# Recurrent calls in the drain steps of a convolution pipeline, placed one or two steps behind the calls that they need

**Profile.** The page is one execution under the profiler, slowest core; times in us unless marked ns, Lnnn a source line. Parts: engine busy times, 40 slices in busy tenths (PEclk is TensorE's granted clock), DMA queues, the critical chain, the costliest instruction groups (busy, mean ns, idle before and its releaser), DMA issues. The chain is left out here.

```text
span 1766.0 us, 21955 instructions
## 1 busy us (share of the span) xinstructions
PE 1350.1 (76%) x7148; PEld 972.3 (55%) x7148; DVE 1070.4 (61%) x2344; ACT 760.4 (43%) x1511; POOL 891.4 (50%) x685
## 2 busy tenths in 40 slices
PE   3489999998679984865898954787783069999993
PEld 2356666665434543544566644676673047777672
DVE  4789999995379955988233323888985113323231
ACT  0257777775467742325332323454443024343430
POOL 6756666665232220000578860005365727777877
PEclk9889999999898886986899986998895579999997
DMA  7831111111001115920455531011121135554422
GB/s 64 59 62 49 50 51 45 44 48 48 1 1 60 48 60 102 168 35 17 100 99 83 99 46 48 13 48 60 50 66 53 56 83 83 84 85 72 71 44 25
DMA packets 178463, 105.09 MB, mean 60 GB/s; under 512 B 50853, under 2 KB 166850, under 8 KB 178370
## 3 DMA queue, kind: packets, MB, share of 16 engines
q1 hardware_dynamic: 137922, 74.17, 17.5%
q0 software_dynamic: 40448, 29.78, 14.4%
HBM read 58.60 MB, written 48.12 MB: 60 GB/s over the span
## 5 line engine op out<-in xcount | busy, mean ns | idle before, releaser
L2400 POOL DMA_INDIRECT out_dram<-mo_yo,mo_ids x160 | 250.2, 1564 | 95.5 <-issue 51.0
L259 DVE SCALAR_TENSOR_TENSOR cnx_y<-top_hT,tok_cw,cnx_y 128x1012 f32<-128x1012 f32 (+2 forms) x192 | 252.9, 1356 | 4.9
L1919 POOL DMA_INDIRECT table<-att_rows,att_sloti x128 | 128.8, 1006 | 222.1 <-DVE att_rows L2132 184.0
L2415 ACT ACTIVATE mo_hs<-mo_psh,mo_b 128x512 f32<-128x512 f32 x160 | 110.0, 687 | 188.9 <-PE mo_psh L2467 188.9
L2467 PE MATMUL mo_psh<-mo_xT,mo_w 128*128 128x512 f32 x320 | 147.9, 606 | 9.6 <-DVE mo_gw L2424 4.5
L2478 PE MATMUL mo_pso<-mo_w,mo_hs 128*128 128x128 f32 x1280 | 149.6, 275 | 1.3 <-DVE mo_yo L2435 1.3
L1549 POOL DMA_INDIRECT moe_xg<-xrows,top_idx x64 | 62.1, 970 | 174.5 <-POOLq L42 151.2
L475 PE MATMUL cnx_ps<-cnx_yn,tok_w 128*128 128x512 f32 x256 | 129.6, 630 | 23.8 <-DVE cnx_yn L269 23.8
L2478 PEld LDWEIGHTS mo_pso<-mo_w,mo_hs 128*128 128x128 f32 x1280 | 146.2, 192 | 1.9 <-DVE mo_yo L2435 1.5
L492 PE MATMUL cnx_ps<-cnx_gl,cnx_w2s 128*128 128x256 f32 x512 | 138.5, 397 | 3.6 <-DVE top_hT L289 3.6
L2431 DVE TENSOR_TENSOR mo_yo<-mo_pso,mo_b 128x512 f32<-128x512 f32 x40 | 27.7, 692 | 185.3 <-DMA out_dram<-mo_yo,mo_ids 155.1
(11 more groups left out here) (399 smaller groups left out, 2948.9 us busy)
## 6 DMA issues: line engine op xcount, KB each, us to landing
cnx_inv<-inv SPq DMA_DIRECT2D x32, 512.0 KB, 3.7
table<-sel_empty SPq DMA_DIRECT2D x8, 1370.0 KB, 25.1
mo_xg<-table SPq DMA_DIRECT2D x40, 274.0 KB, 3.2
moe_w<-L_ffn_w_dram SPq DMA_DIRECT2D x32, 256.0 KB, 3.1
ybuf<-cnx_gl SPq DMA_DIRECT2D x8, 512.0 KB, 3.2
xrows<-cnx_gl SPq DMA_DIRECT2D x8, 512.0 KB, 3.3
att_h<-ybuf SPq DMA_DIRECT2D x8, 512.0 KB, 5.0
out_dram<-att_h SPq DMA_DIRECT2D x8, 512.0 KB, 3.1
```

Of the source, the lines that this page charges most:

```text
L259: last = dve.scalar_tensor_tensor(dst[:, :, a:b], src[:, :, a + o:b + o], w["cw"][:, n // NU, t:t + 1], dst[:, :, a:b], ALU.mult, ALU.add)
L1919: pool.indirect_dma_start(table, bass.IndirectOffsetOnAxis(ap=sloti[:, m % 2, q, t:t + 1], axis=0), rows_out[:, m % 2, t, :], None).then_i ...
L2400: pool.indirect_dma_start(out, bass.IndirectOffsetOnAxis(ap=ids[:, i, t:t + 1], axis=0), yo[:, p.u, t, :], None, bounds_check=T - 1, oob_i ...
L2415: act.activation(hs[:, p.u, m, :], psh[:, m, :], ACT.Gelu, bias=b1[:, p.e, m:m + 1])\
```

**Old kernel.**

- median of 3 runs: 1762.92 us (1759.77 to 1763.61)
- profiled execution: 1767.71 us, span 1766.0 us
- TensorE busy: 1350.1 us (76%)
- VectorE busy: 1070.4 us (61%)
- ScalarE busy: 760.4 us (43%)
- GpSimd busy: 891.4 us (50%)
- VectorE taps, L259: 252.9 us in 192 instructions
- TensorE first widening, L475: 129.6 us busy, 23.8 us idle before

**Computes.**

```python
# convolution block, x: [tokens, 128], four times
h = conv(x, cw, width 7, per channel) + cb
h = layernorm(h) * lg + lb
h = gelu(h @ W1 + B1)                      # 256 wide
h = w * (h * norm(h over time) / mean(norm)) + b + h
x = x + (h @ W2 + B2)
# recurrent block
r = layernorm(x)
g, v = split(layernorm(r) @ W_in.T)
v = conv(v, conv_w, width 5) + conv_b
states = scan(Lambda, v @ Bn.T)            # complex, over time
x = x + (gelu(g) * real(states @ Cc.T)) @ W_out.T + b_out + r
```

**Change tried.** The recurrent calls in the drain steps move to other steps, and some to the start of `rest()`. The calls, their operands and the drain steps of the convolutions are the same.

| call | step before | step after |
|---|---|---|
| ScalarE by_tokens(0) (copies unit 0 by tokens) | +1 | +1 |
| VectorE input_stats(0) | +1 | +2 |
| ScalarE deviations1(0) | +2 | +3 |
| VectorE input_factors(0), input_norm(0) | +2 | +4 |
| ScalarE by_tokens(1) | +3 | +3 |
| VectorE input_stats(1) | +4 | +4, behind input_norm(0) |
| ScalarE deviations1(1) | +5 | +5 |
| TensorE norm_by_channels(0) | +4 | +5 |
| ScalarE norm_by_channels(0), with_norm(0) | +4, +5 | +6 |
| VectorE input_factors(1), input_norm(1) | +5 | +6, rest |
| TensorE widen(0), inputs(0), by_tokens(2) | +5, +6, +6 | rest |
| ScalarE widened(0), gate(0) | +6 | rest |

Steps are counted from NALL.

```diff
 ScalarE
             if n == NALL + 1:
                 act.wait_ge(s_eps, 1)
                 by_tokens(0)
-            if n == NALL + 2:
+            if n == NALL + 3:
                 deviations1(0)
-            if n == NALL + 3:
                 by_tokens(1)
-            if n == NALL + 4:
-                norm_by_channels(0)
             if n == NALL + 5:
-                with_norm(0)
                 deviations1(1)
             if n == NALL + 6:
-                widened(0)
-                gate(0)
+                norm_by_channels(0)
+                with_norm(0)
 
         def rest():
+            widened(0)
+            gate(0)
             for n in range(2, LAST):
                 step(n, n - 1, n - 3, n - 4)
 VectorE
         def early(n):
-            if n == NALL + 1:
+            if n == NALL + 2:
                 input_stats(0)
-            if n == NALL + 2:
+            if n == NALL + 4:
                 input_factors(0)
                 input_norm(0)
-            if n == NALL + 4:
                 input_stats(1)
-            if n == NALL + 5:
+            if n == NALL + 6:
                 input_factors(1)
-                input_norm(1)
 
         def rest():
+            input_norm(1)
             for n in range(2, LAST):
                 step(n, n - 2, n - 3, n - 4)
 TensorE
             if n == NALL + 3:
                 by_tokens(1)
-            if n == NALL + 4:
+            if n == NALL + 5:
                 norm_by_channels(0)
-            if n == NALL + 5:
-                widen(0)
-            if n == NALL + 6:
-                inputs(0)
-                by_tokens(2)
 
         def rest():
+            widen(0)
+            inputs(0)
+            by_tokens(2)
             for n in range(2, LAST):
                 step(n, n - 1, n - 3, n - 4)
```

**Forecast.** The stretch where the convolution pipeline drains into the recurrent block was taken as bound by waits between engines, not any engine's work. 15.1 us returned less 4.6 given back made 10.5 us, hence 1752.5 us, range 1746 to 1760.

**Outcome.** Faster: a run takes 0.63% less time than it did.

The changed kernel takes 1752.32 us (median of 20 runs, 1741.65 to 1761.1), the kernel before 1763.45 us (20 runs, 1754.73 to 1769.25). The ratio is 0.9937, 95% interval 0.992 to 0.9954: 11.1 us faster, between 8.1 and 14.1. The forecast was 1752.5 us.

The account below looks back on a forecast made before the run.

Parts of the forecast that it names:

- The return: Drain, last two normalizations on VectorE: steps of 18.7 and 19.9 us fall to 11.7 us, 15.1 us come back.
- What is given back: Tail of the drain: recurrent calls ahead of the last but one residual delay the last narrowing product, 4 to 5 us.
- The net: Up to the recurrent block's first convolution product and on to the end: 15.1 - 4.6 = 10.5 us gained, 0.6%.
- The rival: Moved-back recurrent chain ends the drain and costs all returned: 1763 us, or 1767; chances 0.09 within 0.2%, 0.04 slower.
- The table loads: ScalarE in the drain: one return of its table to Gelu removed, as square roots follow the last Gelu; no size given.

Follow-up runs that it names:

- front half alone: Changed kernel with all calls from the turned norm of unit 0 on put back to their old steps: 1754.24 us, ratio 0.9935 to the kernel before.
- residual first: Changed kernel with VectorE's factors(0), normalization(0) and statistics(1) moved from NALL+4 to NALL+5, behind the residual of unit 30: 1753.39 us, ratio 0.9927.

**Why the prediction was right, and which term was off.**

**What the gain is.** The last convolution units (29, 30, 31) drain while units 0 and 1 of the recurrent block start on the same engines. The kernel got 11.1 us faster (ratio 0.9937, 0.992 to 0.9954) because VectorE no longer stands twice in a recurrent call, idle for ScalarE (6.28 and 7.17 us before), while the normalization of the next convolution unit waits behind it in program order. Two waits of TensorE for that normalization, 8.29 and 9.83 us, became one of 2.08 us. The distance from the normalization of unit 29 to that of unit 31 fell from 38.59 to 21.24 us. With the statistics of unit 0 alone put back to their old step, the wait of 8.29 us returned and the kernel took 1766.0 us beside 1766.89 us before (ratio 0.9993, 0.9978 to 1.0007): little or nothing of the gain was left. With only the square roots, factors and normalization of unit 0 put back, a wait of 9.82 us returned and the ratio was 0.9964 (0.9946 to 0.9981), 4.8 us above the changed kernel's. The two waits are the main cause.

**The return was put a little too low.** The prediction had the two steps fall to the 11.7 us of the steady pipeline, 15.1 us in all. They fell to 10.06 and 11.18 us, 17.35 us in all. The 11.7 us was not the steady step: in the kernel before, normalizations 26, 27 and 28 come 11.38 us apart (384.92, 396.30, 407.68 us), and only the next comes 11.74 us later, because small calls that prepare recurrent weights stand ahead of it on VectorE (418.31 to 419.42 us). In the changed kernel the same calls take 1.12 us ahead of normalization 29 (409.33 to 410.45 us) and are not repeated. The scales that VectorE computes ahead of these three normalizations start at 408.57, 419.75 and 428.66 us: 11.18 less 1.12 us gives the first step of 10.06, and 8.91 plus the 2.27 us of statistics gives the second of 11.18.

**What is given back was put at half its size.** This is the step that missed. The prediction gave 4 to 5 us, from a normalization of 2.14 us and statistics of 2.3 us that stand ahead of a residual. The trace has 8.89 us, in two parts. From the normalization of unit 31 to the last narrowing product (TensorE's second convolution product, for unit 31) it takes 4.29 us more: the residual of unit 30 stands behind recurrent factors, normalization and statistics on VectorE (450.88 to 457.34 us), and TensorE idles 7.85 us for it, where it idled 2.55 us before. From that product to the first input product it takes 4.60 us more, which the prediction named but put no price on: the product itself took 6.70 us instead of 5.23, and the turned norm (unit 0, transposed by TensorE), its copy and the affine copy (3.17 us) now come behind it one after the other. With those three VectorE calls moved behind the residual the wait was 2.26 us, which is 5.6 of the 8.6 us by which the first input product came sooner. With only the calls from the turned norm on in their old steps it came 3.1 us sooner. Both parts are thus shown where they arise in the traces; the 1.47 us of the longer product are not a matter of order, as this product took 5.11 to 6.70 us over the six traces.

**The net held because the two errors lean against each other.** Up to the first input product the forecast was 10.5 us, and the trace has 17.35 - 8.89 = 8.46 us. This lies within the timed interval of 8.1 to 14.1 us, near its lower end. That the forecast of 1752.5 us met the measured 1752.32 us so closely is therefore luck in part: a return put 2.2 us too low and a price put 4.3 us too low partly cancel, and the rest lies within the noise.

**The rival did not come.** The strongest way to no gain was a moved-back tail that costs all of it. With the later calls (from the turned norm on) in their old steps and only the earlier ones moved, the ratio was 0.9935 (0.9911 to 0.9959), against 0.9937 for the whole change. The tail's move is worth nothing that the timed runs can measure; in the traces it costs 3.1 us up to the first input product.

**The table loads are at most a small part.** The prediction counted one table load of ScalarE less; there are two. In the kernel before, ScalarE loads its table for the square roots at 453.46 us and once more for Gelu at 455.27, 1.28 us each; in the changed kernel the square roots follow the last Gelu, and this pair is gone. The first of the two stood between ScalarE's squares and the square roots that VectorE's factors waited for, so it was a part of TensorE's wait of 9.83 us. But the kernel with only the statistics put back has this pair saved too, and has little or no gain.

**What stays open.** The timed differences to the changed kernel are known to some 4 to 5 us (an estimate from the intervals of the two ratios), and the traces agree with them only roughly. Putting back only the statistics cost 9.9 us of the whole time, 7.65 us between normalizations 29 and 31, and 5.3 us up to the first input product, where shorter products gave 2.3 us of it back. Moving three calls behind the residual gained 5.6 us of wait but 1.8 us of the whole. Behind the first input product the differences blur further: from normalization 29 to the last logits matmul the traces take 257.9 us before, 251.4 changed, 251.9 with the statistics back, 253.6 with the factors back, 243.9 with the front half alone and 241.5 with the three calls behind the residual. There the trace with the statistics back is only 0.5 us behind the changed kernel's. Its span is 18.1 us longer, and 16.0 of that lie ahead of normalization 29, in a start that has nothing to do with the change. Whether each kernel has a start of its own, which would be in its median too, no run here settles, so the timed loss of 9.9 us may hold some of it. The pair with the most equal starts is the kernel before and the one with the front half alone: normalization 29 comes at 419.42 and 419.13 us, the way from there to the last logits is 14.0 us shorter, 11.5 of it up to the first input product, and the medians are 12.65 us apart (1766.89 and 1754.24 us). There the trace and the timing agree on the gain.

**What to carry to other kernels.**

When a second pipeline starts in the drain of a first, ask of every early call not only what it needs, but where on its own engine's stream the producer stands. Here the producer was ScalarE's last call of the same step, and the consumer stood ahead of the first pipeline's next call, which made two engines idle for a result that nobody needed yet. A call that is moved back still holds up whatever follows it: look for the call of the old pipeline behind it that another engine waits for (here a residual), and try the moved calls behind that one. Here this took 5.6 us off the wait in the trace, while a gain of the whole kernel (1.8 us, intervals overlapping) wasn't shown.

**What the runs showed of the hardware.**

**The start of the program varies more than the change is worth.** The table has, for each trace, the start of the last position add (L250, the last of 8, which waits for the gathered embedding rows), and of the normalization of unit 29, from the timelines and the row of that line.

| us | last position add | normalization 29 | between |
|---|---|---|---|
| before | 110.0 | 419.42 | 309.4 |
| changed | 101.0 | 410.45 | 309.5 |
| statistics back | 116.7 | 426.49 | 309.8 |
| factors back | 115.4 | 425.21 | 309.8 |
| front half alone | 109.3 | 419.13 | 309.8 |
| residual first | 114.3 | 424.07 | 309.8 |

The 309 us of convolutions repeat within 0.4 us, while the start in front of them, where TensorE waits for the gathers' DMA (61.8 us in all with the earliest start, 71.6 with the latest), moves by 15.7 us. The code up to there is the same in all six kernels; with one trace of each, whether a kernel has a start of its own or each execution has isn't shown. A pair of profiles can't price a change of 11 us here by its spans; the distance between marks around the change can.

**TensorE's clock came down at other places in each trace.** The first two input products of the recurrence took 7.66 and 7.63 us before, 10.50 and 10.39 after, and 6.00 and 10.51 with the front half alone; the third took 6.00 us in all three kernels. The view of busy time by stretches of TensorE after (length, busy time, granted clock, DMA share, GB/s) has the last narrowing, which follows an idle time of 7.85 us, the two slow products and the third:

```profile
458.00:466.00 8.00, 7.26 (x23) 0.57 0.00 0
472.00:484.00 12.00, 11.38 (x21) 0.59 0.00 0
493.00:504.00 11.00, 10.68 (x15) 0.57 0.00 0
513.00:520.00 7.00, 6.32 (x16) 1.00 0.23 75
```

and before, around the first two products and the third:

```profile
490.00:498.00 8.00, 7.95 (x15) 0.79 0.00 1
508.00:516.00 8.00, 8.00 (x17) 0.80 0.00 0
525.00:532.00 7.00, 6.32 (x16) 1.00 0.24 75
```

A stretch wholly at the lower level (1.2 of 2.4 GHz) would show 0.50, so 0.57 is nearly all time at that level; each of the four slow products before and after follows an idle time of TensorE (3.21 and 5.16 us after, 2.33 and 5.15 us before), the third only 0.68 us. The idle time directly ahead does not settle it: with the front half alone the first product followed 2.32 us and ran 6.00 us, and the fourth took 7.63 us before (548.43 us) with none directly ahead. The Trainium skill, page "TensorE: Matmul & The Clock Gate", section "What's actually happening", says that an idle array falls to 1.2 GHz and that its monitor runs free of the kernel, so that the point of change varies; the slow products behind the longer idle times fit the first, and the different lengths of the same product fit the second. From the first input product to the last logits it took 187.25 us before and 189.2 after, and 184.4 to 189.8 over the six traces, so that this part of the block differs by a few microseconds without any change to its calls.

**A change of ScalarE's table cost 1.3 us.** In the kernel before, the load begins at 453.46 us, takes 1.28 us, and the next activation starts at 454.76. The Trainium skill, page "ScalarE: Activation LUTs", section "What ACT_TABLE_LOAD costs", has the same 1283 ns and adds a drain of about 1380 ns; this trace shows no such drain, and its measurement decides here.

```profile
453.46 1.28 ACT L821 ACT_TABLE_LOAD   x1
454.76 0.30 ACT L821 ACTIVATE cnx_r_r<-cnx_r_ba,cnx_r_eps 128x8 f32<-128x8 f32 x1
454.96 0.28 ACT L824 ACTIVATE cnx_r_rz<-cnx_r_ba,cnx_r_eps 128x8 f32<-128x8 f32 x1
455.27 1.28 ACT L367 ACT_TABLE_LOAD   x1
```
